# Layer 0 of a two-layer vision kernel: column-order transfers in two pieces of 64 rows, column steps fetched strip by strip, and two waits shortened

## The chip, the cores and the metric

The kernel runs on the eight cores of one Trainium2 chip. Each core computes one image of a batch of eight, and the cores exchange nothing. A time is the device time of the slowest core in microseconds (us); lower is better. Engines are called by the names of the profile: PE multiplies matrices, DVE and POOL work elementwise, ACT evaluates functions, SP issues every DMA of this kernel.

## What is computed

Two layers run one after the other on an image of 64 x 64 tokens with 192 channels. The change is in layer 0, which is this, cut to what matters:

```python
xz = einsum('bhwc,dc->bhwd', x, W_in); xl, z = split(xz, 2)       # 384 inner channels each
xc = silu(depthwise_conv3x3(xl) + conv_b)
xs = stack([row order of xc, column order of xc])                # K = 2 sequences of 4096 tokens
B, C, dt = per-token projections of xs                           # 32, 32 and 6 numbers a token
dt = softplus(dt + dt_bias); da = exp(dt * A)
h_t = da_t * h_{t-1} + (dt_t * x_t) B_t;  y_t = h_t C_t           # scan over 4096 tokens, 6 heads of 64
y0 + transpose(y1) -> gate by silu(z) -> W_out -> residual -> MLP
```

Layer 1 (a convolution branch, and a selective scan in four directions) follows and is not touched.

## The kernel before

The program is one list of steps, made ahead of time by `order()`, and each engine runs its own part of it in that order. Engines meet only at semaphores. Each stage has a letter; those around the change are a, b and c.

**Stage a** (projection and convolution) goes through the image in eight strips of eight rows. Per strip, PE and DVE convolve, ACT applies the Silu, and then four chunks of 128 tokens are turned (`a_tokens`): ACT writes each chunk's 524 numbers a token (two sets of B, C and dt, and 384 channels) into one of two SBUF tiles `TK0`, and SP stores it to the DRAM tensor `tkd` (semaphores `tok0`, `tok1`). ACT also keeps the row-order step sizes (6 of a token) in the SBUF tile `PRK`. The column-order step sizes have the tokens in another order, so they are read back from `tkd` by DMA, 24 bytes a token, into `PRK` (`fetch_column_steps`, line 1976, semaphore `dt1`): image rows 0 to 55 after chunk 29, rows 56 to 63 when stage b sets up.

**Stage b** (the scan) first sets up (`b_setup`): DVE adds the bias to `PRK` (its first increment of the semaphore `b_dve`), ACT, DVE and PE turn the steps into decays, POOL fills some tiles with zeros (lines 1814 to 1822, semaphore `b_fill`), SP loads a constant, the first three token tiles and the initial states, stores the decays' rows to `spd` and reads them back. Before an engine writes where stage a had its data, it calls `take_over(e, "a")`, which waits for everything in `ENDS["a"]` and `END_DMAS["a"]`; `("b_dve", 1)`, the bias, is one of these.

Then come 64 units. Unit u works on chunk c = u // 2 of 128 tokens, in row order where u is even (k = 0), in column order where it is odd (k = 1). A column-order chunk is two image columns of 64 tokens. Each unit has one token tile loaded by SP (`fetch_tokens`, a ring of six tiles, semaphores `ring0` to `ring4` and `xin0`), four steps (`b.prepare`, `b.mix`, `b.out`, `b.store`) woven over successive rounds, and one store of its 128 x 384 result from the tile `YO` to `y0d` (`b_store`, line 2043, four tiles in turn, semaphores `yo0` to `yo3`). Fetches run about three rounds ahead of their use. For k = 1 the DRAM side of the load and of the store is a view of three dimensions, whose first has the two columns and whose second the 64 image rows:

```python
tkc  = K.tkd.rearrange("(h c w) n -> c w h n", h=64, w=2)
ycol = K.y0d[1].rearrange("(h c w) n -> c w h n", h=64, w=2)
```

SP takes its work strictly in order: in each round the store of a finished unit (it waits for `b_ysum`, the last DVE operation of the unit), then for even units two small reads of `spd`, then the load of a later unit's tokens. With unit 56's store, SP also issues five loads of weights and activations for stage c. All DMAs are recorded at the helper's line 1954, all matrix products at line 703 and ACT's work at line 1106, so the tiles tell them apart: `RA<-tkd` a token load, `y0d<-RA` a result's store, `tkd<-RB` a chunk's store in stage a, `RB<-tkd` the column steps.

**Stage c** (gate and MLP) begins with `take_over(e, "b")`, which waits for the last results to land in `y0d`, and reads them back (`RA<-y0d`).

Of the kernel before, what the change touches and what calls it, by code (L numbers as in the profile page):

```python
# [43 lines left out]
PE_TAPS = 3  # L44

EARLY, LATE_TAPS = 4, 5


def token_ring(u):
# [24 lines left out]
NU = len(UNITS)  # L74
# [20 lines left out]
NTK, AHEAD = 6, 3  # L95
# [204 lines left out]
def released(name, i, p):  # L300
# [7 lines left out]
    if name == "h.base":  # L308
# [4 lines left out]
SHARED = {  # L313
    "pe_bank": {"b": 64, "s": 2 * BY_POOL[NU]}, "act_copy": {"b": 64, "s": 2 * BY_POOL[NU]},
    "po_mul": {"b": 64, "s": BY_POOL[NU]},
    **{f"ring{j}": {"b": 16 * len(range(j, 64, NTK)), "s": 16 * len(range(j, NU // 2, ND)) if j < ND else 0} for j in range(5)},
    **{f"tok{j}": {"a": 256, "h": 64} for j in range(2)},
    "weights": {"a": 32, "b": 16, "d": 48, "e": 16, "f": 48},
    "rim": {"a": 1, "d": 1, "e": 1},
# [2 lines left out]
    "half": {"a": 24, "e": 16}, "silu": {"a": 8, "e": e_silus(7)},  # L322
    "mean": {"g": 8, "e": 8}, "xm": {"g": 16, "e": 8}, "sq": {"g": 16, "e": 8},
    "var": {"g": 8, "e": 8}, "vr": {"g": 8, "e": 8}, "rstd": {"g": 8, "e": 8},
    "xin0": {"a": 64, "b": 16 * len(range(5, 64, NTK)), "d": 64}, "xin1": {"a": 64, "d": 64},
    "xt0": {"g": 384, "a": 64, "c": 64},
    "xt1": {"g": 384, "a": 64, "c": 64},
}
# [13 lines left out]
        "xin0": None, "xin1": None, "xj": {"a": 128},  # L342
        "tok0": None, "tok1": None,
        **{f"rows{j}": {"b": 512} for j in range(2)}, **{f"strip{j}": {"c": 64} for j in range(2)},
        "dt1": {"b": 64}, "sp": {"b": 96}, "h0": {"b": 32},
        **{f"ring{j}": None for j in range(5)},
        **{f"yo{j}": {"b": 256} for j in range(4)},
        "y01": {"c": 256}, "x1o0": {"c": 64}, "x1o1": {"c": 64},
        "xlo0": {"d": 64}, "xlo1": {"d": 64},
        "zo0": {"e": 64}, "zo1": {"e": 64},  # L350
# [16 lines left out]
class Flow:  # L367
# [53 lines left out]
    def before(self, step, j=0):  # L421
        return self.banks[step, j][1]

    def take_over(self, e, phase):

        for name, n in ENDS[phase]:
            e.wait_ge(*self.at(name, n, phase))
        for name in END_DMAS[phase]:
            of = (SHARED[name] if name in SHARED else DMAS[name])[phase]
            e.wait_ge(*self.at(name, of, phase))  # L430
# [261 lines left out]
def tensor_steps(K, X):  # L692
# [86 lines left out]
    def b_prepare(u, hf):  # L779
        c, k = divmod(u, 2)  # L780
        if hf == 0:
            tk = K.TK[u % NTK]
            pe.wait_ge(*X.at(token_ring(u), 16 * (u // NTK + 1), "b"))
            pb = bank(("b.prepare", u, 0), 0)
            if u:
                product(pb, u - 1)

            for g in range(3):
                mm(pb[32 * g:32 * g + 32, 0:128], tk[:, 0:32], K.IDENT, True, True)
            pe.transpose(pb[0:32, 128:256], tk[:, 32:64], K.IDENT).then_inc(S["b_cbT"], 1)  # L790
            if u == 0:
                pe.wait_ge(*X.at("b_fill", 4))
            pe.wait_ge(*X.at(f"rows{c % 2}", 32 * (c // 2 + 1), "b"))
        pb = bank(("b.prepare", u, hf), 1 - hf)
        for h in range(3):
            q = (k * 6 + hf * 3 + h) * 128
            t = mm(pb[:, h * 128:(h + 1) * 128], K.RL[c % 2][:, 1, q:q + 128], K.RL[c % 2][:, 0, q:q + 128], True, True)
        t.then_inc(S["b_decay"], 1)
# [726 lines left out]
def vector_steps(K, X):  # L1525
# [40 lines left out]
    def b_setup(_, p):  # L1566
        S0, S1, S2, DT, SB_, DTT, PRK = K.S0, K.S1, K.S2, K.DT, K.SB_, K.DTT, K.PRK
        a = VCOL["dtb0"][0]

        def heads(t):  # L1570
            return t.rearrange("p (c h) -> p c h", c=32)
        if p == 0:
            v.wait_ge(*X.at("a_tk", 64))
            v.wait_ge(*X.at("dt1", 64))
            tt(heads(PRK), heads(PRK), K.V[:, a:a + 12].unsqueeze(1).to_broadcast([128, 32, 12]), ADD).then_inc(S["b_dve"], 1)
        if p == 1:
            X.take_over(v, "a")
        if p == 2:
            v.wait_ge(*X.at("b_act", 1))
            stt(DT, PRK, 0.0, S0, MAX, ADD).then_inc(S["b_dve"], 1)  # L1580
        if p == 3:
            v.wait_ge(*X.at("b_dve", 2))
            tt(heads(S0), heads(DT), DV0[:, 0:12].unsqueeze(1).to_broadcast([128, 32, 12]), MUL).then_inc(S["b_dve"], 1)
        if p == 5:
            p1, p2 = X.bank(("b.setup", 0, 4), 0), X.bank(("b.setup", 0, 4), 1)
            v.wait_ge(*X.at("b_pe", 1))
            v.tensor_copy(S1, p1[:, 0:384]).then_inc(S["b_dve"], 1)
            v.wait_ge(*X.at("b_dve", 4))
            v.wait_ge(*X.at("b_act", 3))
            tt(S2, p2[:, 0:384], S1, SUB).then_inc(S["b_dve"], 1)  # L1590
            v.wait_ge(*X.at("b_act", 2))
            tt(K.LN, S1, K.LN, SUB).then_inc(S["b_dve"], 1)
        if p == 7:
            pb = X.bank(("b.setup", 0, 6))
            d3 = DT.rearrange("p (u h) -> p u h", u=64)
            v.wait_ge(*X.at("b_act", 4))
            tt(DTT, d3, S2.rearrange("p (u h) -> p u h", u=64), MUL).then_inc(S["b_dve"], 1)
            v.wait_ge(*X.at("b_pe", 2))
            v.tensor_copy(SB_[:, 0, :], pb[:, 0:384]).then_inc(S["b_dve"], 1)
            v.wait_ge(*X.at("b_dve", 8))  # L1600
            tt(S0, pb[:, 0:384], SB_[:, 0, :], SUB).then_inc(S["b_dve"], 1)
            v.wait_ge(*X.at("b_dve", 9))
            v.tensor_copy(SB_[:, 1, :], S0).then_inc(S["b_dve"], 1)
            v.wait_ge(*X.at("b_dve", 10))
            tt(SB_[:, 2, :], S0, SB_[:, 1, :], SUB).then_inc(S["b_dve"], 1)

            pb = X.bank(("b.setup", 0, 7))
            v.wait_ge(*X.at("b_pe", 3))
            v.tensor_copy(K.SL[:, 0, :], pb[:, 0:384]).then_inc(S["b_dve"], 1)
            v.wait_ge(*X.at("b_dve", 12))  # L1610
            tt(K.S3, pb[:, 0:384], K.SL[:, 0, :], SUB).then_inc(S["b_dve"], 1)
            v.wait_ge(*X.at("b_dve", 13))
            v.tensor_copy(K.SL[:, 1, :], K.S3).then_inc(S["b_dve"], 1)
            v.wait_ge(*X.at("b_dve", 14))
            tt(K.SL[:, 2, :], K.S3, K.SL[:, 1, :], SUB).then_inc(S["b_dve"], 1)
# [7 lines left out]
    def b_out(u, p):  # L1623
        k = u % 2
        yo, hs = K.YO[u % 4], K.HS[k][0:96, :]
        if p == 0:
            pb = X.bank(("b.out", u, 0))
            v.wait_ge(*X.at("b_carry", u + 1))
            if u == 0:
                v.wait_ge(*X.at("b_act", 5))  # L1630
            if u >= 4:
                v.wait_ge(*X.at(f"yo{u % 4}", 16 * (u // 4)))
            tt(yo.rearrange("p (h q) -> p h q", h=6), pb[:, 0:384].rearrange("p (h q) -> p h q", h=6),
               K.ES[:, u * 6:u * 6 + 6].unsqueeze(2).to_broadcast([128, 6, 64]), MUL).then_inc(S["b_yo"], 1)
            v.wait_ge(*X.at("po_mul", u + 1, "b"))
            tt(hs, K.HF[k], pb[0:96, 384:512], ADD).then_inc(S["b_state"], 1)
        else:
            v.wait_ge(*X.at("b_y", u + 1))
            v.wait_ge(*X.at("b_yo", u + 1))
            tt(yo, yo, X.bank(("b.out", u, 1))[:, 0:384], ADD).then_inc(S["b_ysum"], 1)  # L1640
# [151 lines left out]
def gpsimd_steps(K, X):  # L1792
# [15 lines left out]

    def b_setup(_, p):
        if p == 0:  # L1810
            X.take_over(po, "a")

            for hs in K.HS:
                po.memset(hs, 0.0)
            for cc in K.CC:
                po.memset(cc, 0.0)
            for rl in K.RLF:
                po.memset(rl, 0.0).then_inc(S["b_fill"], 1)
            po.wait_ge(*X.at("b_fill", 2))
            for rl in K.RL:  # L1820
                po.memset(rl[32:64, 0, :], -1.0)
                po.memset(rl[0:32, 1, :], 1.0).then_inc(S["b_fill"], 1)

    def b_prepare(u, hf):
        if hf:
            return
        tk = K.TK[u % NTK]
        po.wait_ge(*X.at(token_ring(u), 16 * (u // NTK + 1), "b"))
        if u == 0:
            po.wait_ge(*X.at("b_dve", 7))  # L1830
        if u >= 3:
# [112 lines left out]
def sync_steps(K, X):  # L1944
# [28 lines left out]
            sp.wait_ge(*X.at("silu", i + 1, "a"))  # L1973
            dma(K.xc0[:, :, strip(i)].rearrange("j p n -> p j n"), K.XJS.rearrange("p (j n) -> p j n", j=3), "xj")

    def fetch_column_steps(begin, end):

        for j in range(2):
            sp.wait_ge(*X.at(f"tok{j}", 4 * end, "a"))
        raw = K.PRK.rearrange("p (c k h) -> p c k h", c=32, k=2)  # L1980
        for w in range(2):
            dma(raw[64 * w + begin:64 * w + end, :, 1, :],
                K.tkd.rearrange("(h c w) n -> w h c n", h=64, w=2)[w][begin:end, :, 134:140], "dt1")

    def a_tokens(m, p):
        c = 4 * (m // 3) + p
        sp.wait_ge(*X.at("a_tk", 2 * c + 2))
        dma(tkv[c], K.TK0[c % 2], f"tok{c % 2}")
        if c == 29:
            fetch_column_steps(0, 56)  # L1990

    def b_setup(_, p):
        if p == 0:
            fetch_column_steps(56, 64)
        if p == 1:
            X.take_over(sp, "a")
            dma(K.SUMS, A["consts"][:, CCOL["tri"][0]:CCOL["ones"][1]], "weights")
            for u in range(AHEAD):
                fetch_tokens(u)
# [11 lines left out]
    def fetch_tokens(u):  # L2011
# [5 lines left out]
        if k == 0:  # L2017
            dma(K.TK[u % NTK], K.tkd[c * 128:(c + 1) * 128, :], token_ring(u))
        else:
            dma(K.TK[u % NTK][:, 0:454], tkc[c][:, :, 70:524], token_ring(u))  # L2020

    def b_fetch(u, p):
        c, k = divmod(u, 2)
# [10 lines left out]
    def b_store(u, p):  # L2034
# [5 lines left out]
            fetch_rows(0)  # L2040
            fetch_rows(1)
        sp.wait_ge(*X.at("b_ysum", u + 1))
        dma(ycol[c] if k else K.y0d[0, c * 128:(c + 1) * 128, :], K.YO[u % 4], f"yo{u % 4}")

    def fetch_rows(i):

# [384 lines left out]
```

## Time and profile before

| | us |
|---|---|
| median of three runs | 2453.38 (2452.51 to 2493.51) |
| the profiled execution, its own time | 2445.81 |
| its span, slowest core (core 1) | 2444.0 |
| the other cores' spans | 2405.9 to 2440.4 |

All rows are of core 1 unless they say otherwise, and times in them count from the start of its span. Stage b runs there from about 190 us (the set-up) over 218 us (the first result is stored) to 544 us (stage c reads the results). A timeline row has the start, the time taken, the engine, the line, the operation, the tiles and a count; in brackets stands how long the engine sat idle before, and what released it. For SP the time taken is that of issuing. A row of a table by stretches has the stretch, its length, each engine's busy time with its instructions in brackets, the granted clock of TensorE as a share of full speed, the DMA engines' mean busy share and GB/s.

### The profile page before, as it was taken

The page shows a single profiled execution, that of the slowest core. Times are in us where ns is not written, and L with a number is a line of the kernel's source. Part 1 is how long each engine was busy: PE and PEld are TensorE (multiplying, and loading weights), DVE is VectorE, ACT ScalarE, POOL GpSimd, SP SyncE. Part 2 cuts the span into 40 slices and gives each one's busy share as a digit, 9 for nine tenths or more (in the row PEclk, how much of TensorE's full clock was granted, in tenths as well). Part 3 has the DMA queues.
Part 4 walks back from the last instruction along what each step waited for, and adds up shares of the span by engine and source line. Part 5 has one row for each costly group of instructions (what it writes and reads, how often), then busy time and mean ns, then how long its engine had stood idle before and what let it go on. Part 6 is the DMA issues. An engine that isn't in the chain of part 4 may idle for free. (4 is left out here: it accounts for less than half of the span.)

```text
span 2444.0 us, 29800 instructions; the slowest of 8 cores (2405.9 to 2444.0 us)
## 1 busy us (share of the span) xinstructions
PE 1880.2 (77%) x9778; PEld 859.5 (35%) x9778; DVE 1711.6 (70%) x1467; ACT 1235.6 (51%) x2228; POOL 1455.8 (60%) x782
## 2 busy tenths in 40 slices
PE   7976899967898979567866676664788878767867
PEld 3554778753333423222221211111222222213425
DVE  3664444433222437478987999989999999889894
ACT  4654443421244546586775666655545455544542
POOL 1225555532101003287886888878888888879783
PEclk9997886787999989778888887776888988878788
DMA  3432222234223112656566565567655566687563
GB/s 93 146 133 78 92 92 89 90 105 126 95 69 99 32 52 85 157 171 180 153 175 160 154 173 158 156 173 171 150 137 141 148 161 161 151 180 172 132 155 89
DMA packets 170732, 319.78 MB, mean 131 GB/s; under 512 B 30120, under 2 KB 87700, under 8 KB 170580
## 3 DMA queue, kind: packets, MB, share of 16 engines
q1 hardware_dynamic: 170580, 317.87, 47.9%
q8 instruction: 81, 1.33, 0.2%
q14 instruction: 71, 0.58, 0.1%
HBM read 226.31 MB, written 91.49 MB: 130 GB/s over the span
## 5 line engine op out<-in xcount | busy, mean ns | idle before, releaser
L1911 POOL TENSOR_TENSOR SC<-SC,BRS 128x1024 f32<-128x1024 f32 x384 | 901.0, 2358 | 215.6 <-PE PY L703 114.1
L1753 DVE TENSOR_TENSOR_SCAN SC<-SC,CR,PU 128x1024 f32<-128x1024 f32 x245 | 575.0, 2347 | 65.3 <-ACT SC L1106 33.6
L703 PE MATMUL PU<-PTS,SELB 128*128 128x512 bf16 x658 | 236.1, 446 | 343.7 <-DVE SC L1753 321.7
L1106 ACT ACTIVATE SC<-SC,A 128x1024 f32<-128x1024 f32 x329 | 375.2, 1142 | 125.1 <-DMA SC<-dld 121.4
L1529 DVE TENSOR_TENSOR PU<-PU,BRS 128x1024 f32<-128x1024 f32 x329 | 397.9, 1210 | 45.4 <-PE PU L703 45.3
L703 PE MATMUL PY<-SC,CB 128*32 128x256 f32 x3072 | 281.6, 449 | 0.2
L703 PE MATMUL PU<-RA,RB 128*128 128x64 f32 (+3 forms) x774 | 228.7, 449 | 19.2 <-DVE RA L1529 16.6
L703 PEld LDWEIGHTS PU<-PTS,SELB 128*128 128x128 bf16 x658 | 52.9, 104 | 541.5 <-issue 534.3
L1753 DVE TENSOR_TENSOR_SCAN SC<-SC,PU 128x1024 f32<-128x1024 f32 x84 | 192.1, 2287 | 34.0 <-ACT SC L1106 24.3
L1842 POOL TENSOR_TENSOR RB<-RA,RB 128x768 f32<-128x768 f32 x64 | 116.0, 1812 | 165.8 <-issue 85.0
L703 PE MATMUL PB<-RA,PX 96*128 96x512 f32 x288 | 170.7, 683 | 0.6 <-ACT SC L1106 0.6
L1106 ACT ACTIVATE RA<-PB 96x512 bf16<-96x512 f32 (+4 forms) x241 | 110.0, 465 | 111.8 <-PE PB L703 69.2
L703 PEld LDWEIGHTS PU<-RA,RB 128*128 128x128 f32 (+2 forms) x774 | 128.5, 215 | 104.4 <-issue 85.4
L703 PEld LDWEIGHTS PY<-SC,CB 128*32 128x32 f32 x3072 | 70.7, 118 | 218.4 <-issue 175.9
L1917 POOL TENSOR_TENSOR SC<-SC,BRS 128x1024 f32<-128x1024 f32 x55 | 129.7, 2358 | 10.6 <-ACT SC L1106 10.2
L1864 POOL TENSOR_TENSOR RA<-RA 128x1536 f32<-128x1536 f32 x8 | 27.3, 3417 | 179.0 <-DMA RA<-y0d 179.0
L1106 ACT ACTIVATE SC<-PB 128x512 f32<-128x512 f32 x110 | 61.1, 595 | 131.2 <-PE PB L703 90.0
L1532 DVE SCALAR_TENSOR_TENSOR T<-RA,V,T 128x512 f32<-128x512 f32 x96 | 82.3, 858 | 52.2 <-POOL T L1803 49.6
L703 PE MATMUL PB<-RA,RB 128*128 128x64 f32 (+2 forms) x478 | 115.5, 393 | 1.7 <-issue 1.7
L1106 ACT ACTIVATE RA<-PU 128x384 f32<-128x384 f32 (+2 forms) x194 | 74.6, 385 | 79.0 <-DVE PU L1529 61.7
L1753 DVE TENSOR_TENSOR_SCAN SC<-PU,CR,SC 128x1024 f32<-128x1024 f32 x43 | 100.1, 2328 | 3.0 <-POOL SC L1917 2.1
L1803 POOL TENSOR_TENSOR T<-T,PX 128x512 f32<-128x512 f32 x24 | 33.3, 1388 | 112.8 <-ACT PX L1106 112.8
(301 smaller groups left out, 3133.3 us busy)
## 6 DMA issues: line engine op xcount, KB each, us to landing
SC<-dld SPq DMA_DIRECT2D x192, 512.0 KB, 5.5
BRS<-bcd SPq DMA_DIRECT2D x64, 512.0 KB, 8.9
PTS<-ptd SPq DMA_DIRECT2D x288, 64.0 KB, 4.1
ptd<-RA SPq DMA_DIRECT2D x22, 576.0 KB, 4.5
y0d<-RA SPq DMA_DIRECT2D x64, 192.0 KB, 11.0
RA<-y0d SPq DMA_DIRECT2D x16, 768.0 KB, 6.4
yd<-YS SPq DMA_DIRECT2D x96, 128.0 KB, 3.7
tkd<-RB SPq DMA_DIRECT2D x32, 262.0 KB, 2.4
```

Of the source, the lines that this page charges most:

```text
L703: return nc.tensor.matmul(out, w, x, start=start, stop=stop, skip_group_check=True)
L1106: return ac.activation(out, in_, f, **kw)
L1529: return v.tensor_tensor(out, a, b, op)
L1532: return v.scalar_tensor_tensor(out, a, s, b, op0, op1)
L1753: v.tensor_tensor_scan(h, a, x, 0.0 if first else K.CR[:, gi:gi + 1], MUL, ADD).then_inc(S["s_scan"], 1)
L1803: po.tensor_tensor(o, o, o8, ADD).then_inc(S["side"], 1)
L1842: po.tensor_tensor(K.MM[u % 2].rearrange("p (h t) -> p h t", h=6), K.EE[u % 2].rearrange("p (h t) -> p h t", h=6), K.GS[u % 2].unsqueeze(1 ...
L1864: po.tensor_tensor(K.Y0, K.Y0, K.Y1, ADD).then_inc(S["c_ysum"], 1)
L1911: po.tensor_tensor(K.HC[:, w % NHC, :], K.H[:, w % NH, :], K.BR[:, (w // 24) % NBR, 1, w % 2, :], MUL).then_inc(S["s_mulC"], 1)
L1917: po.tensor_tensor(K.H[:, w % NH, :], K.H[:, w % NH, :], K.BR[:, (w // 24) % NBR, 0, w % 2, :], MUL).then_inc(S["po_mul"], 1)
```

## The change

Token loads and result stores in column order are issued as two transfers of 64 rows, one for each image column; the counts that others wait for are 32 instead of 16 for odd units (`landed`). The column steps are fetched strip by strip, eight image rows at a time, from chunk 5 on; the last eight rows still when stage b sets up. POOL's zeroing and SP's first loads of stage b no longer wait for the bias.

```diff
+def landed(u):
+
+    return 16 * (1 + u % 2)
...
-        "dt1": {"b": 64}, "sp": {"b": 96}, "h0": {"b": 32},
+        "dt1": {"b": 256}, "sp": {"b": 96}, "h0": {"b": 32},
...
-        **{f"yo{j}": {"b": 256} for j in range(4)},
+        **{f"yo{j}": {"b": 16 * landed(j)} for j in range(4)},
...
-    def take_over(self, e, phase):
+    def take_over(self, e, phase, but=()):
 
         for name, n in ENDS[phase]:
-            e.wait_ge(*self.at(name, n, phase))
+            if name not in but:
+                e.wait_ge(*self.at(name, n, phase))
...
-            pe.wait_ge(*X.at(token_ring(u), 16 * (u // NTK + 1), "b"))
+            pe.wait_ge(*X.at(token_ring(u), landed(u) * (u // NTK + 1), "b"))
...
-            v.wait_ge(*X.at("dt1", 64))
+            v.wait_ge(*X.at("dt1", 256))
...
-                v.wait_ge(*X.at(f"yo{u % 4}", 16 * (u // 4)))
+                v.wait_ge(*X.at(f"yo{u % 4}", landed(u) * (u // 4)))
...
-            X.take_over(po, "a")
+            X.take_over(po, "a", ("b_dve",))
...
-    def fetch_column_steps(begin, end):
-
+    def fetch_column_steps(i):
+
+        begin, end = 8 * i, 8 * i + 8
...
-        if c == 29:
-            fetch_column_steps(0, 56)
+        if c % 4 == 1 and c > 4:
+            fetch_column_steps(c // 4 - 1)
 
     def b_setup(_, p):
         if p == 0:
-            fetch_column_steps(56, 64)
+            fetch_column_steps(7)
         if p == 1:
-            X.take_over(sp, "a")
+            X.take_over(sp, "a", ("b_dve",))
...
-            dma(K.TK[u % NTK][:, 0:454], tkc[c][:, :, 70:524], token_ring(u))
+            for w in range(2):
+                dma(K.TK[u % NTK][64 * w:64 * w + 64, 0:454], tkc[c][w][:, 70:524], token_ring(u))
...
-        dma(ycol[c] if k else K.y0d[0, c * 128:(c + 1) * 128, :], K.YO[u % 4], f"yo{u % 4}")
+        if k == 0:
+            dma(K.y0d[0, c * 128:(c + 1) * 128, :], K.YO[u % 4], f"yo{u % 4}")
+        else:
+            for w in range(2):
+                dma(ycol[c][w], K.YO[u % 4][64 * w:64 * w + 64], f"yo{u % 4}")
```

## Rows read from the trace of the kernel before

**Rows 1.** Timeline of SP, stage b: stores of results, and their end

```profile
218.20 0.35 SPq L1954 DMA_DIRECT2D y0d<-RA  x1
...
229.25 0.52 SPq L1954 DMA_DIRECT2D y0d<-RA  x1
...
242.44 3.45 SPq L1954 DMA_DIRECT2D y0d<-RA  x1
...
252.69 3.14 SPq L1954 DMA_DIRECT2D y0d<-RA  x1
...
395.24 1.52 SPq L1954 DMA_DIRECT2D y0d<-RA  x1
...
401.93 0.52 SPq L1954 DMA_DIRECT2D y0d<-RA  x1
...
507.79 7.29 SPq L1954 DMA_DIRECT2D RB<-spd  x2
...
515.75 21.90 SPq L1954 DMA_DIRECT2D y0d<-RA  x6
543.62 0.92 SPq L1954 DMA_DIRECT2D RA<-y0d  x2
```

**Rows 2.** Engines by stretches of stage b

```profile
218.00:236.00 18.00, 17.89 (x215) 15.23 (x209) 11.35 (x25) 9.74 (x29) 12.38 (x16) 1.00 0.32 93
...
218.00:516.00 298.00, 268.68 (x2645) 225.14 (x2640) 138.00 (x295) 120.74 (x354) 155.84 (x179) 0.83 0.30 96
```

**Rows 3.** DMA view, 240 to 260 us: busy tenths, GB/s (40 slices), issues

```profile
DMA  1121111111113888611111211111111147974111
GB/s 51 51 84 51 56 51 47 49 49 52 49 52 117 323 124 258 248 46 51 51 51 51 84 51 57 57 46 51 50 52 49 49 169 274 144 295 187 47 51 51
...
y0d<-RA SPq DMA_DIRECT2D x4, 192.0 KB, 11.6
RA<-tkd SPq DMA_DIRECT2D x2, 227.0 KB
```

**Rows 4.** DMA view, 2414 to 2420 us, transfers of 32 rows

```profile
q1 hardware_dynamic: 807, 0.66, 38.6%
...
XT<-yd SPq DMA_DIRECT2D x12, 64.0 KB, 1.9
```

**Rows 5.** Engines by stretches, around a fall of the clock

```profile
267.00:273.70 6.70, 4.54 (x51) 3.65 (x50) 3.46 (x8) 2.54 (x7) 3.50 (x6) 1.00 0.27 87
273.70:280.50 6.80, 6.72 (x45) 5.68 (x46) 1.60 (x3) 2.05 (x6) 2.63 (x3) 0.50 0.34 110
```

**Rows 6.** Timeline, end of stage a and set-up of b

```profile
160.53 5.00 SPq L1954 DMA_DIRECT2D tkd<-RB  x4
171.12 0.37 SPq L1954 DMA_DIRECT2D xc<-RB  x1
...
176.41 2.93 SPq L1954 DMA_DIRECT2D RB<-tkd  x2
...
179.39 2.24 SPq L1954 DMA_DIRECT2D tkd<-RB  x2
185.25 1.38 SPq L1954 DMA_DIRECT2D RB<-tkd  x2
188.79 0.56 DVE L1529 TENSOR_TENSOR RB<-RB,V 128x384 f32<-128x384 f32 x1 [19.21 <-DMA RB<-tkd]
189.55 0.35 POOL L1814 MEMSET RA<- 128x128 f32 x2 [29.52 <-DVE RB L1529]
...
197.75 0.56 DVE L1529 TENSOR_TENSOR RA<-PU,RA 128x384 f32<-128x384 f32 x1 [0.37 <-ACT RA L1106]
...
199.69 0.94 ACT L1106 ACTIVATE RA<-RA 128x384 f32<-128x384 f32 x2 [2.04 <-POOL RB L1822]
```

**Rows 7.** DMA issues of the whole run: KB each, median us to landing

```profile
tkd<-RB SPq DMA_DIRECT2D x32, 262.0 KB, 2.4
```

**Rows 8.** Timeline, end of stage b

```profile
536.59 0.55 DVE L1529 TENSOR_TENSOR RA<-RA,PB 128x384 f32<-128x384 f32 x1 [0.68 <-PE PB L703]
```

More of the change, by code:

```diff
@@ L315 @@
     "po_mul": {"b": 64, "s": BY_POOL[NU]},
-    **{f"ring{j}": {"b": 16 * len(range(j, 64, NTK)), "s": 16 * len(range(j, NU // 2, ND)) if j < ND else 0} for j in range(5)},
+    **{f"ring{j}": {"b": landed(j) * len(range(j, 64, NTK)), "s": 16 * len(range(j, NU // 2, ND)) if j < ND else 0} for j in range(5)},
     **{f"tok{j}": {"a": 256, "h": 64} for j in range(2)},
@@ L324 @@
     "var": {"g": 8, "e": 8}, "vr": {"g": 8, "e": 8}, "rstd": {"g": 8, "e": 8},
-    "xin0": {"a": 64, "b": 16 * len(range(5, 64, NTK)), "d": 64}, "xin1": {"a": 64, "d": 64},
+    "xin0": {"a": 64, "b": landed(5) * len(range(5, 64, NTK)), "d": 64}, "xin1": {"a": 64, "d": 64},
     "xt0": {"g": 384, "a": 64, "c": 64},
@@ L1827, in b_prepare @@
         tk = K.TK[u % NTK]
-        po.wait_ge(*X.at(token_ring(u), 16 * (u // NTK + 1), "b"))
+        po.wait_ge(*X.at(token_ring(u), landed(u) * (u // NTK + 1), "b"))
         if u == 0:
```

## The prediction

> **What bounds the kernel now.** I read the spans of all cores first: 2405.9 to 2444.0 us, and all eight have the same stages, so the slowest (core 1) can stand for them. The chain that ended last covers only the end of layer 1 and says nothing of layer 0; so I went by SP's timeline, on which every unit of stage b shows as one store. At first the stores are (229.25 - 218.20) / 3 = 3.68 us apart [rows 1]. Then two units take 252.69 - 242.44 = 10.25 us, and at another place one unit takes 401.93 - 395.24 = 6.69 us [rows 1]. From the first store to the 59th, at 515.75, the mean of 58 intervals is 297.55 / 58 = 5.13 us. Three paces, so three limits.
>
> The table by stretches names two of them. At 3.68 us a unit PE is busy 17.89 of 18 us at full clock (1.00, its upper level of 2.4 GHz), and no other engine is above 15.3, so PE itself is the limit [rows 2]. At 6.69 us PE works at the granted 0.50, its lower level of 1.2 GHz. Over the whole stretch the clock is 0.83, so 34% of the time was at the lower level [rows 2].
>
> The third limit, 5.1 us a unit, is in the DMA view [rows 3]. Most slices move 47 to 57 GB/s at a busy share of one tenth; a few move 250 to 320 GB/s at six to nine tenths. One tenth to two of the busy share of 16 engines is about two engines, at 25 GB/s each. Which transfers are these? In column order a pair of units loads 227 KB and stores 192 KB; 419 KB (429 thousand bytes) at 50 GB/s are 8.6 us. The pair's row-order transfers (128 x 524 and 128 x 384 numbers, 465 thousand bytes) take 1.6 us at about 290 GB/s. Together 10.2 us, which is the pair's measured 10.25. So I take it that the column transfers go through two engines, one for each of the two columns that lead their view; these set the pace, and SP's issues stall behind them (3.45 and 3.14 us instead of 0.35 to 0.52 [rows 1]).
>
> The clock hangs on the same thing. It fell at 273.7 us after a stretch in which PE was busy 4.54 of 6.70 us [rows 5]; where PE was busy throughout at full clock, as from 218 to 236, it stayed. In the tables of the other cores, too, each fall of this stage follows a stretch in which PE had waited.
>
> **The change part by part.** First, the two transfers of 64 rows, the part that matters. Bounds: if a half still goes through one or two engines, 50 GB/s stays and nothing is gained; if it spreads like a row-order transfer, about 290 GB/s. The nearest row is between: twelve transfers of 32 rows moved 0.66 MB in 6 us, 110 GB/s, and each landed in 1.9 us, though up to several were in flight at once [rows 4]. Two engines at 25 GB/s can't do that, so a leading dimension of 32 rows spreads, and I take the upper end for 64. Then a pair's 873 KB take 3.1 us of its 7.36 (2 x 3.68), and PE becomes the limit. Two more issues a pair cost SP 2 x 0.52, beside six at up to 0.52: 4.2 of 7.36 us, hidden. Without that slack they would cost, below nothing: rival (d).
>
> Here the Trainium skill can be held against the trace. "DMA: Bandwidth & Descriptors", section "Rules for kernel authors", advises against two transfers to disjoint partition halves, since both use all 16 engines anyway and serialize; by that the sum below would be 4.5 us. The same page (section "Why a DMA increments its semaphore by 16 and not by 1") takes the number of engines from what divides the outermost dimension of both sides, which is 2 for the two-column view and 16 for its halves; by that the sum is the one that I make. The plateau of two engines' worth [rows 3] bears out the second.
>
> With PE busy throughout, nothing brings the clock down any more, so the units at 6.69 us go too. From first to 59th store: 58 x 3.68 = 213.4 instead of 297.55, a gain of 84.1. What is late next is the burst with unit 56: five loads of about 2 MB, for which SP stood 7.29 us at the reads of `spd` [rows 1]. At 290 GB/s it lasts 7 us; tokens are fetched three units (11 us) ahead. It costs 0 to 9 us, and as the lead just covers it I take 2. Gain 82.
>
> Second, the end of stage b. From 515.75 to stage c's first read at 543.62 are 27.9 us [rows 1], and the last result was ready at 536.59 + 0.55 = 537.1 [rows 8]: five units in 21.4 us, then 6.5 us until the last store had landed. After: three units at 3.68 and two without a following `b.prepare` at about 2.8 are 16.6, and the store (issue 0.35, landing between 1.9 [rows 4] and 11.6 [rows 3]; I take 4) 4.3. 20.9 instead of 27.9: gain 7.
>
> Third, the column steps. The two transfers of 56 rows held SP from 176.41 to 179.34; chunks 30 and 31 were stored behind them at 179.39, and SP waited until 185.25 for their landing before it fetched the last rows [rows 6]. With pieces of eight rows SP is held 1.38 us (the row at 185.25). Chunk 31 is ready at about 179.6, its store is issued then and lands some 2.4 us later, the median of these stores [rows 7]: 182.0. Gain 3.2, and the bias at 188.79 comes earlier by as much. The six earlier pieces add 6 x 1.38 us of issuing in stage a; SP idles there from 165.5 to 171.1 between two bursts [rows 6], and nothing is queued behind but a store with a strip to spare. I take nothing; without that cover it would be 8.3 us. That the bias waits for 256 instead of 64 counts the same last transfer.
>
> Fourth, the waits. POOL's zeroing started after the bias, at 189.55, and its last piece released ACT at 199.69 [rows 6]; ACT's other input was ready at 197.75 + 0.56 = 198.3. Now it starts when the chunks have landed (182.0) and ends 10.1 us later, 3 us ahead of need. Gain 1.3; what is late next is DVE's subtraction. SP's constant and first tokens move ahead of the bias: no one waited for them, no gain. They are issued behind the last column steps, so they don't delay these; at most by 1.5 us.
>
> The waits for 32 take no place of their own: the result tile's on DVE, with the next unit's products queued behind, is four units (14.7 us) after the store, the token ring's three units.
>
> Sum: 82 + 7 + 3.2 + 1.3 = 93.5 us. Span 2444.0 becomes 2350.5; the profiled execution's own 2445.81 becomes 2352. The median of the runs, 2453.4, lies 7.6 above that execution; I carry that over: **2360 us**. Nothing behind stage b changes but its start. A change of 2%, 49 us, is about what a measurement of this kernel tells from none.
>
> **The rivals.** (a) The halves don't spread but go one behind the other, because what limits is the row stride of the column view. For it: each row of a column transfer is a separate piece of 1.8 KB. Against: row-order rows are hardly longer and reach 290 GB/s [rows 3], and 32-row transfers spread. Time: 2453.4 - 4.5 = 2449. (This is where the advice against two halves in the Trainium skill, named above, would end.) (b) The clock keeps its 34% at the lower level, by falls of another cause than idle PE. For it: once low, it stayed low with PE busy 6.72 of 6.80 us [rows 5]. Against: the onsets [rows 5]. Pace: 1 / (0.66 / 3.68 + 0.34 / 6.69) = 4.34, a gain of 45.8; with 2 lost to the burst and 9 of the rest, 53: 2400. (c) The other side: once PE works without a pause on all eight cores, the clock is held at the lower level for most of stage b. 58 x 6.69 = 388, 90.5 more than now, and the last five units some 8 more, less 4.5: 2453 + 94 = 2547. It turns slower from about 65% at the lower level on (0.35 / 3.68 + 0.65 / 6.69 gives 5.2 us). Against: 18 us at 1.00 at this load [rows 2], with seven more such rows in the other cores' tables. (d) SP becomes the limit: each added issue stalls like those now, 3.4 us. A pair is 3.1 + 2 x 3.4 = 9.9 us, 4.95 a unit: gain 10 and 9 elsewhere, 2434. Against: those stalls came from the full two engines.
>
> **How the numbers follow.** Chances: forecast 0.82, (a) 0.06, (b) 0.06, (c) 0.02, (d) 0.04. The forecast's own range goes from 2345 (no loss at the burst, store landing in 2 us, other cores with less to lose) to 2385 (burst 9, stage a 8.3, some units at the lower level). The range reaches to (b): 2338 to 2402. Faster by over 2%: the forecast and most of (b), 0.87; same: (a), (d), some of (b), 0.11; slower: 0.02.
>
> **What would show it.** Right: stores 3.7 us apart all through stage b; PE busy in nearly all of it at 1.00; no plateau at 50 GB/s; stores landing in about 4 us; SP's issues all near 0.5; POOL's zeroing from about 182, and ACT's step at 199.69 no longer released by POOL; stage c reading at about 449; later stages as long as before. Wrong: a plateau that stays (a), stores above 4 us apart with the clock at 0.5 while PE is busy (b, c), or SP issuing without a break (d).

## The result, and the profile after

| | before | after |
|---|---|---|
| median of four runs, us | 2452.95 | 2370.40 |
| ratio, 95% interval | | 0.962 (0.9565 to 0.9674) |
| profiled execution, its own time | 2445.81 | 2357.39 |
| its span, slowest core | 2444.0 (core 1) | 2355.6 (core 2) |
| mean span of the eight cores | 2426.4 | 2344.3 |

The change is faster by 3.8%; 0.962 of 2453 us is 2360. One of the four executions on either side was disturbed and is longer; the ratio leaves it out, but the one after lifts the median above.

First the stores of results, in SP's timeline after, on the slowest core (core 2); they answer to [rows 1]. A column store now counts as x2. The last rows are the end of stage b.

```profile
302.49 1.10 SPq L1960 DMA_DIRECT2D y0d<-RA  x2
303.69 0.72 SPq L1960 DMA_DIRECT2D RB<-spd  x2
304.52 2.26 SPq L1960 DMA_DIRECT2D RA<-tkd  x2
306.83 0.59 SPq L1960 DMA_DIRECT2D y0d<-RA  x1
307.52 0.37 SPq L1960 DMA_DIRECT2D RA<-tkd  x1
309.85 1.11 SPq L1960 DMA_DIRECT2D y0d<-RA  x2
...
427.71 1.11 SPq L1960 DMA_DIRECT2D y0d<-RA  x2
...
433.95 0.45 SPq L1960 DMA_DIRECT2D y0d<-RA  x1
435.16 1.12 SPq L1960 DMA_DIRECT2D y0d<-RA  x2
...
438.76 22.42 SPq L1960 DMA_DIRECT2D y0d<-RA  x9
462.93 0.93 SPq L1960 DMA_DIRECT2D RA<-y0d  x2
```

A pair of units takes 309.85 - 302.49 = 7.36 us, or 3.68 a unit. SP issues for 1.10 + 0.72 + 2.26 + 0.59 + 0.37 = 5.0 us of it here, 3.7 where no issue is long. The one irregular place is the burst with unit 56: 6.24 us between two stores and then 1.21.

The engines by stretches on the same core, columns as in [rows 2]:

```profile
230.00:420.00 190.00, 190.00 (x2329) 162.95 (x2326) 120.76 (x259) 105.91 (x311) 135.65 (x154) 1.00 0.47 127
...
440.00:450.00 10.00, 8.60 (x80) 7.15 (x77) 4.10 (x10) 3.60 (x11) 5.26 (x6) 0.74 0.49 155
```

PE is busy for all of 190 us at 1.00. Only at the end, behind the burst, does it wait, and there the clock falls.

The DMA view from 240 to 260 us, for comparison with [rows 3]:

```profile
DMA  5795821015560265875540008640557298840017
GB/s 138 245 308 101 277 96 38 0 33 129 135 135 31 33 200 134 301 262 143 151 168 4 0 0 181 148 89 12 98 164 196 92 332 97 268 180 0 0 34 163
...
RA<-tkd SPq DMA_DIRECT2D x3, 262.0 KB, 3.2
y0d<-RA SPq DMA_DIRECT2D x3, 192.0 KB, 2.0
y0d<-RA SPq DMA_DIRECT2D x6, 96.0 KB, 2.2
RA<-tkd SPq DMA_DIRECT2D x4, 113.5 KB, 2.7
```

The plateau of 50 GB/s has gone; there are slices with no traffic at all, and transfers land in 2 to 3 us.

Last the set-up, with times of core 2, whose stage a ended some 9 us later than the traced core's before; so look at distances, not at times:

```profile
188.11 2.58 SPq L1960 DMA_DIRECT2D tkd<-RB  x2
193.39 1.35 SPq L1960 DMA_DIRECT2D RB<-tkd  x2
...
193.47 0.35 POOL L1820 MEMSET RA<- 128x128 f32 x2 [21.57 <-DMA tkd<-RB]
...
206.23 0.94 ACT L1112 ACTIVATE RA<-RA 128x384 f32<-128x384 f32 x2 [0.69 <-DVE RA L1535]
```

POOL's zeroing is released by the chunks' landing, not by the bias, and ACT's step no longer waits for POOL but 0.69 us for DVE; in [rows 6] it waited 2.04 us for POOL.

### The profile page after: what moved, and what is told of

It reads as the page before. It is cut to its first block and busy times, and to the rows that moved or that the text cites. A ratio compares the mean times of both kernels' runs of the same rounds, so it can differ in the third digit from the quotient of the medians.

```text
span 2355.6 us, 29786 instructions; the slowest of 8 cores (2328.7 to 2355.6 us)
## 1 busy us (share of the span) xinstructions
PE 1806.1 (77%) x9684; PEld 815.4 (35%) x9778; DVE 1712.0 (73%) x1467; ACT 1236.6 (52%) x2228; POOL 1456.0 (62%) x782
## 5 line engine op out<-in xcount | busy, mean ns | idle before, releaser
L709 PE MATMUL PU<-PTS,SELB 128*128 128x512 bf16 x594 | 215.9, 440 | 358.2 <-DVE SC L1759 324.2
L709 PE MATMUL PU<-RA,RB 128*128 128x64 f32 (+3 forms) x774 | 219.4, 430 | 19.1 <-DVE RA L1535 14.2
L709 PEld LDWEIGHTS PU<-RA,RB 128*128 128x128 f32 (+2 forms) x774 | 116.2, 194 | 106.3 <-issue 89.6
L1870 POOL TENSOR_TENSOR RA<-RA 128x1536 f32<-128x1536 f32 x8 | 27.4, 3419 | 164.9 <-DMA RA<-y0d 164.8
L709 PE MATMUL PB<-RA,RB 128*128 128x64 f32 (+2 forms) x478 | 108.8, 374 | 1.8 <-issue 1.8
```

What stands on the lines that cost most here:

```text
L709: return nc.tensor.matmul(out, w, x, start=start, stop=stop, skip_group_check=True)
L1870: po.tensor_tensor(K.Y0, K.Y0, K.Y1, ADD).then_inc(S["c_ysum"], 1)
```

## The experiments

For each kernel I read three distances on all eight cores from the timelines and took their means. "Stage b" is the time from the first stored result to stage c's first read, "landing" that from the last strip's store (`xc<-RB`) to the last column steps, "set-up" that from the bias to the first stored result. The ratios of x5, x6 and x8 rest on two or three times each and have wide intervals; what those runs say is read from stage b.

| kernel | stage b (least to most) | landing | set-up | ratio to before |
|---|---|---|---|---|
| before | 321.8 (319.0 to 325.4) | 13.8 | 28.7 | |
| after | 235.9 (233.0 to 243.3) | 11.5 | 27.6 | 0.962 (0.9565 to 0.9674) |
| x1 split alone | 234.4 (233.0 to 236.4) | 14.0 | 29.1 | 0.963 (0.9564 to 0.9697) |
| x2 all but the split | 322.1 (321.3 to 325.7) | 11.4 | 27.5 | 1.0011 (0.9976 to 1.0047) |
| x3 cut another way | 344.0 (342.4 to 350.0) | 13.7 | 29.4 | 1.0127 (1.007 to 1.0184) |
| x4 loads split only | 245.9 (243.5 to 250.5) | 11.5 | 27.7 | 0.9699 (0.9648 to 0.975) |
| x5 stores split only | 242.2 (239.5 to 246.9) | 10.9 | 27.3 | 0.9634 (0.9477 to 0.9792) |
| x6 more PE work, after | 289.2 (289.2 to 289.3) | 11.1 | 28.4 | 0.9869 (0.9686 to 1.0053) |
| x7 more PE work, before | 323.8 (323.1 to 326.0) | 13.7 | 30.1 | 0.9976 (0.9934 to 1.0018) |
| x8 burst spread | 233.1 (233.0 to 233.2) | 10.9 | 27.3 | 0.962 (0.9484 to 0.9756) |
| x9 waits back | 234.6 (233.2 to 237.8) | 11.1 | 29.1 | one time, 2354.5 us |
| x10 four pieces | 237.5 (234.8 to 240.3) | 11.5 | 27.8 | 0.968 (0.9624 to 0.9736) |
| x11 fewer products | 232.2 (232.2 to 232.3) | 11.2 | 27.4 | 0.9607 (0.9537 to 0.9677) |
| x12 four of six heads | 209.6 (206.7 to 211.4) | 11.1 | 26.8 | profile alone |

**x1 and x2: which part carries it.** x1 is the kernel before with the split; x2 the changed kernel with whole column transfers.

> The kernel before with the two transfers of 64 rows alone; column steps and waits as before. My theory: the split carries nearly all of the gain. Stage b takes about 236 us from the first stored result to stage c's first read (322 before, mean of the cores), stores 3.68 us apart, and the time falls by about 86 us (ratio 0.965); the set-up stays as before (29 us from the bias to the first stored result). Rival: column steps and waits carry a part that can be measured: ratio 0.975 or more.

> The changed kernel with single transfers in column order again; column steps by strips and the shortened waits stay. My theory: 3.5 us gained at the most (2.3 at the landing of the last chunks, 1.2 at the zeroing), ratio 0.997 to 1.000, stores 5.1 us apart on average and the plateau of 50 GB/s back. Rival: the pieces by strips cost stage a about 3 us, as its end 3 us later in the changed kernel's profile may say: ratio 1.000 to 1.002 and stage a longer on all cores. A second rival, that the waits let the stage run better: ratio below 0.99.

x1 has the whole gain, x2 none: its 3.6 us in the set-up (13.8 to 11.4, 28.7 to 27.5) are inside what the time scatters. x2's rival, a longer stage a, was open after the first profile, where the last strip was stored 3 us later on average than before. It isn't the pieces: the strips two to eight took 91.8 us there against 92.2 before, and over ten kernels with pieces and four without, the last strip was stored at 173.6 us in both means.

**x3: two pieces, but the other way.**

```diff
-                dma(K.TK[u % NTK][64 * w:64 * w + 64, 0:454], tkc[c][w][:, 70:524], token_ring(u))
+                dma(K.TK[u % NTK][:, 227 * w:227 * w + 227], tkc[c][:, :, 70 + 227 * w:297 + 227 * w], token_ring(u))
```

The stores likewise; the rest as before.

> The kernel before, its column transfers also cut into two, but by their numbers a token (227 and 227 loaded, 192 and 192 stored) with all 128 rows and both columns in each piece. My theory, that the two columns that lead the view confine a transfer to two engines: the plateau of 50 GB/s stays, stores stay about 5.1 us apart or further (shorter pieces of a row), ratio 0.995 or more. Rival, that two transfers in flight are what helps: stores 3.7 us apart, ratio 0.965. Rival, that the row stride limits: also no gain, but then x1 should show none either.

The DMA view of x3, 300 to 320 us on core 1:

```profile
DMA  1111111111179681211111112111111129795111
GB/s 48 54 52 46 46 46 46 51 42 46 45 256 235 180 300 63 80 49 48 47 50 50 46 46 58 46 46 46 48 46 47 47 106 335 129 284 192 47 45 49
```

The plateau stays, a little lower (mostly 46 to 48 GB/s with rows half as long), and the kernel is slower by 1.3%. So it isn't the number of transfers, and with x1 beside it not the stride between rows either. Nor is it that the view has three dimensions, which x1 changes too: the last strip's store of [rows 6], `xc<-RB`, has a view of three dimensions led by 128 rows, and the DMA view of the kernel before from 171 to 175 us (0.1 us a slice) shows it at 330 to 450 GB/s:

```profile
GB/s 0 0 0 0 0 0 0 0 0 41 266 328 389 451 369 389 348 369 430 430 348 389 348 389 410 389 348 389 369 348 246 82 0 0 0 0 0 0 0 0
...
xc<-RB SPq DMA_DIRECT2D x1, 768.0 KB, 3.5
```

What counts is what leads the view: two columns here and before, 64 rows in the change. That the plateau is two engines can be read more closely than from tenths. A stretch of it in the kernel before:

```profile
300.00:304.00 4.00, 2.64 (x33) 2.25 (x31) 2.29 (x5) 1.45 (x4) 2.43 (x3) 1.00 0.13 51
```

A busy share of 0.13 of 16 engines is 2.1 engines, at 51 GB/s. In the changed kernel the two halves of a column store run alone between 310.9 and 312.1 us (core 2, 309 to 313 us, 0.1 us a slice; their slices add up to 197 thousand bytes):

```profile
DMA  4974757787741000000259992159966201012000
GB/s 42 147 168 126 189 210 273 273 314 293 273 168 42 0 0 0 0 0 0 61 138 261 215 215 62 31 138 261 246 138 154 47 0 31 0 61 92 0 0 0
```

Each half keeps up to nine tenths of the engines busy, at up to 261 GB/s. That two columns leading a view mean two engines is the rule of the Trainium skill on how many engines a transfer takes ("DMA: Bandwidth & Descriptors", section "Why a DMA increments its semaphore by 16 and not by 1"), and both kernels agree with it: 0.13 of the engines before, up to nine tenths after. In the same page's "Rules for kernel authors" the Trainium skill advises against two halves, because both use all 16 engines either way; here the whole transfer used two, and x1 measures 0.963 against that advice.

**x4, x5 and x10: how much of the split is needed.** x4 leaves the stores whole, x5 the loads; x10 cuts both into four pieces of 32 rows.

> The changed kernel with its column stores single again; loads stay split. My theory with two engines at 25 GB/s each: a pair still has 197 thousand bytes on the two engines, 3.9 us, and the other 697 thousand bytes at 290 GB/s, 2.4 us: 6.3 us, less than PE's 7.36. So stores stay 3.68 us apart, and only the end is later by about 2 to 4 us (the last column store lands later): ratio 0.963 to 0.967. Rival, that the gain goes with the bytes that are spread (54% of them): about 4.4 us apart, ratio 0.98.

> The changed kernel with its column loads single again; stores stay split. My theory (two engines at 25 GB/s each): a pair has 232 thousand bytes on them, 4.6 us, and 662 thousand bytes at 290 GB/s, 2.3 us: 6.9 us against PE's 7.36. So still 3.68 us a unit, nearer to the edge than with the loads split, and from the first stored result to stage c about 236 to 247 us. Rival, that latency of the loads decides and not the bytes on two engines: loads late, about 4.5 to 5 us a unit, 290 to 320 us.

> The changed kernel with the column transfers in four pieces of 32 rows instead of two of 64; four more issues a pair of units. My theory: 32 rows spread as 64 do, PE stays the limit at 3.68 us a unit, and SP, at about 3.7 us of issues a pair now, goes to about 6 of 7.36: stage b 233 to 244 us as now. Rival, that SP or the number of pieces is next in line: stores over 3.9 us apart, 250 us or more.

In x4 and x5 the stores are 3.7 us apart up to the burst, as the bytes on the two engines say: below PE's 7.36 us a pair, it doesn't matter by how much. x5's stage b, 6 us longer than the changed kernel's, is in the expected range. The end of x4 was mis-sized: it is 10 us longer than the changed kernel, not 2 to 4. Its DMA view from 425 to 465 us on core 0 (a slice is 1 us) shows why:

```profile
DMA  4899899997246611111110410000011361111110
GB/s 145 295 353 315 236 208 218 245 302 212 89 89 196 236 51 52 48 49 50 67 49 31 147 63 0 0 0 0 6 32 35 63 200 51 28 31 38 51 51 5
```

Behind the burst of loads for stage c, the column stores run at about 50 GB/s for seven slices, and the last ones again at the end, when nothing hides them: the list of waits has ACT 10.7 us at `y0d<-RA` before stage c. In x10 the pace is 3.7 us on average, every other store late by 0.5 us or more. SP's rows for a pair of units on core 1:

```profile
300.00 1.70 SPq L1960 DMA_DIRECT2D y0d<-RA  x4
301.80 0.69 SPq L1960 DMA_DIRECT2D RB<-spd  x2
302.59 1.69 SPq L1960 DMA_DIRECT2D RA<-tkd  x4
304.32 0.42 SPq L1960 DMA_DIRECT2D y0d<-RA  x1
304.85 0.36 SPq L1960 DMA_DIRECT2D RA<-tkd  x1
307.36 1.70 SPq L1960 DMA_DIRECT2D y0d<-RA  x4
```

4.9 us of issuing in 7.36: twice the pieces cost SP 1.2 us a pair, and the units nothing up to the burst with unit 56; from the first to the 59th store x10 takes 217.7 us against 213.8.

**x6, x7 and x12: is PE the limit, and was it?** x6 and x7 add the same four products to each unit, after and before; x12 leaves out the products of two heads of six, and with them a third of a sum on DVE (0.42 us instead of 0.55). The added ones write columns that nothing reads.

```diff
             py = bank(("b.out", u, 1))
+            for _ in range(4):
+                mm(py[:, 384:512], K.IDENT, K.IDENT, True, True)
```

> The changed kernel with four more matrix products of 128x128 in each unit, into columns of PSUM that nothing reads. My theory, PE is the limit of stage b now: each unit is longer by what the four take, 0.6 to 1.0 us, so 40 to 65 us in all, and PE busy throughout at full clock. Rival, that a chain through DVE, ACT and POOL sets 3.68 us: stage b 0 to 15 us longer.

> The same four products in each unit of the kernel before. My theory, two engines set its pace at 5.1 us and PE has 1.4 us a unit to spare: stage b between 310 and 325 us as before (322), and as PE waits less, the clock falls seldom (granted clock over stage b 0.95 or more instead of 0.83 to 0.90). Rival, PE at its changing clock sets the pace of the kernel before: 40 to 65 us longer. Rival on the clock, that its falls have nothing to do with PE's waiting: the clock as before.

> The changed kernel without the within-chunk products of heads 4 and 5 (two of six in each unit; their sum on DVE is left out with them, so this part of layer 0 is not computed). The six take 1.50 us at full clock one after another, so 0.50 us of PE's 3.68 go. My theory, PE alone sets the pace: 3.18 us a unit, stage b 32 us shorter (204 instead of 236), PE still busy throughout. Rival, that something else is next within 0.28 us, which would also explain the unchanged pace with two turned copies fewer: 3.6 us or more a unit, and PE waits.

A stretch of each, x6 and x7 on core 1, x12 on core 0:

```profile
222.00:420.00 198.00, 198.00 (x2299) 175.18 (x2291) 101.66 (x218) 88.55 (x259) 113.37 (x131) 1.00 0.37 102
```

```profile
218.00:516.00 298.00, 280.39 (x3141) 243.76 (x3140) 139.00 (x297) 120.93 (x354) 155.63 (x179) 0.99 0.30 97
```

```profile
230.00:380.00 150.00, 150.00 (x1908) 125.59 (x1906) 106.88 (x232) 94.87 (x279) 122.39 (x139) 1.00 0.53 143
```

x6: stores 4.58 us apart, 0.89 more, and stage b 53 us longer: PE's work counts in full. x12: 3.24 us apart, 0.44 less, PE still busy throughout: PE is the limit, with nothing else within 0.44 us. Stage b lost 26 us, not 32. One reason is that two products take 0.44 us and not the 0.50 that a third of the six's 1.50 would be, since that row overlaps the next. The six in the changed kernel (core 2), then the four in x12 (core 0), each with the row that starts behind them:

```profile
300.37 1.50 PE L709 MATMUL PU<-RA,RB 128*128 128x64 f32 x12
301.71 0.33 PE L709 MATMUL PU<-RB 128*128 128x128 bf16 x3
```

```profile
300.15 1.06 PE L709 MATMUL PB<-RA,RB 128*128 128x64 f32 x8
301.05 0.33 PE L709 MATMUL PB<-RB 128*128 128x128 bf16 x3
```

From start to start that is 1.34 us against 0.90. The rest is the burst and the end: 24 us went up to the 59th store and 2 behind it. x7 is the surprise of the study. The clock, 0.83 in [rows 2], is 0.99 over the same stretch on all eight cores once PE waits less, so the falls did come from PE's waiting. And stage b is as long as before: from the first to the 59th store 293.6 us on the mean of the cores, 294.1 before. The units at 6.69 us had cost next to nothing, at most 3.5 us, on core 1 (297.55 to 294.08). I read it so that the two engines worked on while PE was slow; after the slow units the stores of the kernel before follow 3.7 us apart for a while:

```profile
408.62 0.34 SPq L1954 DMA_DIRECT2D y0d<-RA  x1
415.32 0.52 SPq L1954 DMA_DIRECT2D y0d<-RA  x1
420.10 0.34 SPq L1954 DMA_DIRECT2D y0d<-RA  x1
423.79 0.52 SPq L1954 DMA_DIRECT2D y0d<-RA  x1
427.47 1.89 SPq L1954 DMA_DIRECT2D y0d<-RA  x1
```

**x8 and x11: a better version?** x8 spreads the burst over the stores of units 8, 16, 24, 32 and 40. x11 is x8 with one turned copy of C in place of three:

```diff
-            for g in range(3):
-                mm(pb[32 * g:32 * g + 32, 0:128], tk[:, 0:32], K.IDENT, True, True)
+            mm(pb[0:32, 0:128], tk[:, 0:32], K.IDENT, True, True)
...
-            act(cc[32:64, 256:384], pb[32:64, 0:128], ACT.Copy)
-            act(cc[64:96, 384:512], pb[64:96, 0:128], ACT.Copy).then_inc(S["b_cb"], 1)
+            act(cc[32:64, 256:384], pb[0:32, 0:128], ACT.Copy)
+            act(cc[64:96, 384:512], pb[0:32, 0:128], ACT.Copy).then_inc(S["b_cb"], 1)
```

> The changed kernel with the five loads for stage c issued one by one with the stores of units 8, 16, 24, 32 and 40 instead of all with unit 56's. My theory: the stall of 6 to 7 us between two stores there, the waits for tokens and for result tiles at the end and the fall of the clock on three cores go; stage b 229 to 232 us on all cores (233 to 243 now), the time 2 to 6 us less. Rival: the loads only move and stall the units elsewhere: 234 us or more.

> The kernel with the five loads spread, and two products a unit fewer on PE: the turned C goes once to PSUM instead of three times, and ACT copies it three times from there. My theory, PE alone sets 3.68 us now: three such products take 0.42 us at full clock, so a unit becomes shorter by 0.28 us (3.40 us) and stage b by about 18 us (215 instead of 233). Rival, that SP, the DMAs or the chain through the other engines is next within 0.28 us: 3.5 us or more a unit.

x8 does what was expected in the stage: 233.1 us on every core, where the changed kernel has up to 243. The expected 229 to 232 was missed by 1 us, and the time can't tell 3 us. x11 missed. The pace stayed at 3.7 us with PE busy throughout. The three products in the changed kernel (core 2) and the one in x11 (core 5), timeline of PE:

```profile
432.31 0.42 PE L709 MATMUL PB<-CB,RA 128*32 128x128 f32 x6
```

```profile
302.06 0.41 PE L709 MATMUL PU<-CB,RA 128*32 128x128 f32 x2
```

One takes as long as three; x12 shows that nothing else held the pace. The three go to different rows of PSUM, and I read the rows so that they ran beside one another; no run varies the rows alone.

**x9: the waits alone.** POOL and SP wait for the bias again.

> The changed kernel in which POOL and SP wait for the bias again before zeroing and loading. My theory: from the bias to the first stored result 28.7 to 29.4 us, as in the kernels with the wait (27.3 to 27.7 without), ACT's step again released by POOL's last zeroing; 1.3 to 1.7 us of the time, which the time itself can't show. Rival: what shortened that stretch is the earlier token loads or the split, and it stays at 27.5.

Set-up 29.1 us, as with the wait elsewhere (28.7 to 30.1) against 26.8 to 28.4 without. On the slowest core ACT's step is released by POOL again:

```profile
199.49 0.94 ACT L1112 ACTIVATE RA<-RA 128x384 f32<-128x384 f32 x2 [2.03 <-POOL RB L1828]
```

## Why the prediction was right, and where not

The forecast was 2360 us, a gain of 93.5; the ratio gives 93 (80 to 107). That it is so close is partly luck. The terms were read from core 1, whose stage b was the longest; on the mean of the cores the terms measure 80.3 up to the 59th store, 5.6 at the end of stage b, 2.3 and 1.1 in the set-up, 89.3 together, where 82, 7, 3.2 and 1.3 were forecast. Stage c's first read moved by 86.3 (540.3 to 454.0), as stage a ended 3 us later in the profile after. On core 1 itself stage b went from 325.4 to 243.3 us, 82 instead of 89, and all of the miss is at its end. By its steps:

- *Pace of 5.1 us set by two engines that carry the column transfers*: right. x3 keeps them and the plateau, x1 removes both; x4 and x5 give the full pace as soon as those engines have less than 7.36 us of work a pair.
- *PE becomes the limit at 3.68*: right, by x6 and x12. First to 59th store on core 2: 438.76 - 225.14 = 213.6 us, where 213.4 and 2 for the burst were forecast.
- *The clock*: the falls go, as said, and from the cause said (x7). But "three paces, so three limits" was wrong: the lower clock was no limit of its own. All of the 5.13 us was the two engines' pace, but for 3.5 us of core 1's 297.55. The sum didn't suffer, since it took the new pace from PE alone; rival (b) was priced by a pace that such falls would set only if PE were the limit.
- *The burst, 2 us*: it costs 0.2 at the 59th store and comes back at the end. *The end, 20.9 us*: 24.2 on core 2, about 22 on the mean of the cores, 29 on core 1, 19.4 to 20.4 on the five cores where the clock didn't fall. The missing term is a wait of PE for tokens behind the burst (1.4 us on core 2, 1.9 on core 1) and a fall of the clock after it; x8 removes both, and its end takes 19.4. That is below the forecast, as a store lands in about 2 us and not in 4.
- *Column steps, 3.2 us*: 2.3. *Waits, 1.3 us*: 1.1, and x9 takes away 1.5. No cost in stage a, as assumed.
- *Later stages as long as before*: on the mean of the cores they last 1886 to 1905 us in the profiles of all kernels here, 1886 before and 1890 after. This scatter, more than the set-up's 3.4 us, decides which core is slowest and is why the set-up can't be seen in the time.

Rival (a) is refuted by x1, (b) and (c) by PE at 1.00, (d) by x10, where SP still idles for a third of a pair.

## What to carry to other kernels

Look for a plateau in the DMA view: a steady small rate at a small busy share, between bursts that reach several times as much, says that some transfers use few engines, and the dimension that leads their view is the first suspect; cut the transfer so that a long one leads. Then find by how much it must shrink: splitting either the loads or the stores was nearly enough here (242 and 246 us of stage b against 236, from 322), as the next limit stood close. And a slow clock beside another limit is a symptom: x7 removed it, and stage b got no shorter.

## What the runs showed that was not expected

Removing nearly every fall of PE's clock in stage b (0.83 to 0.99 on core 1 from 218 to 516 us) left its mean length at 323.8 us against 321.8. Three products of 32 output rows each, to three row groups of PSUM, took 0.42 us together and one alone 0.41. Two transfers with pieces of a row half as long lowered the rate of the two engines only from about 50 to 46 or 47 GB/s. For a pair's 429 thousand bytes that is an estimated 0.55 to 0.75 us, 18 to 24 us over 32 pairs, and stage b is 22 us longer. Whether the shorter pieces or the doubled number of transfers do it, no run tells.
